# Two early loads issued by ScalarE's queue instead of SyncE's, and exp's table set loaded first

## The chip, the cores and the metric

The kernel runs on the 8 cores of one Trainium2 chip, two sequences of 512 tokens on each core, without traffic between cores. The metric is the device time in microseconds of the slowest core. Each core has TensorE (PE), VectorE (DVE), ScalarE (ACT), GpSimd (POOL) and SyncE (SP), and 16 DMA engines that all its loads and stores share.

## What is computed

x has 16 sequences of 512 tokens and 256 features. A layer norm goes ahead of a Mamba-2 layer and of a feed-forward layer, another one behind each, and both are added to x:

```python
x = x + layernorm(attn(layernorm(x)))      # attn: x + mamba2(x)
x = x + layernorm(ffn(layernorm(x)))       # ffn: ternary W1, W2 and an exact gelu

# mamba2, the part that the loads below feed
zxbcdt = x @ in_proj_w.T                   # z, xBC (768 channels), dt (8 heads)
xBC = silu(einsum('blck,ck->blc', windows, conv_w) + conv_b)     # 4 taps
dt = softplus(dt + dt_bias); A = -exp(A_log); dA = exp(dt * A)
# scan over time with a state of 64 x 128 per head, gate with silu(z),
# rms norm times norm_w, then out_proj_w
```

## The kernel before

A core's 1024 tokens are 8 tiles of 128 (t), taken in pairs (n = 0 to 3); pairs 0 and 1 are the first sequence, 2 and 3 the second. Everything stays in SBUF. The order of the work is written out by hand in one list, ORDER. Each engine runs the steps that it owns in the order of that list and waits on semaphores; a step whose data is late holds all that stands behind it on its engine.

SP issues all loads, one after the other, without waiting (`load`, L491): x's tile 0 (semaphore x_first[0]), tile 1 (x_first[1]), pair 1 (x_ld[1]), w_x's group 0 (1 of 6 blocks of 128 channels, 128 KB), group 1 (2 blocks, 256 KB), cols (small columns: taps, biases, A_log), group 2 (3 blocks, 384 KB), w_z, w_dt, x's pairs 2 and 3, w1, w_out, w2 and b2. A tile of x has 128 KB, a pair 256 KB, w_z and w_out 512 KB each, w1 and w2 1024 KB each.

The steps at the start, by engine:

- DVE: "ln1 first" and "u first" give mean and variance of tiles 0 and 1 one by one (L742 to L746) and normalise them into u (L750); "ln1" and "u" do it for a pair (L729 to L736, L761). POOL computes the power -1/2 between them (L571, L576). "uT lo" (L767) takes the low part of the transposed u; "taps" (L784) adds two or three of the four conv taps.
- PE: "uT" transposes u (L1265, into pT), "conv in" multiplies with w_x's high part (L1302) and low part (L1320). The first three convolution steps are done for the first pair alone ("conv in" 0 to 2); then come "uT" of the later pairs.
- ACT: "uT hi" (L1095) copies the transposed u to its high part uTh; "w hi" (L1076) the high parts of w_x's groups and of w_z; "a log" (L1085) takes exp of A_log from cols; "tap0" and "tap1" (L1106, L1116) take the first taps.
- POOL: constants, "w lo" (L593), the low parts, and "wout scale" (L601), which multiplies w_out by norm_w. Behind "wout scale" on POOL stands the low part of w_z, then the sums of taps.

ACT's functions need a table set. The helper `use` (L1061) loads one where the set changes; exp's set (EXP_LN) is asked for first in "a log". A load ahead of the first copy, which the profile shows under L1095, isn't in the source.

Of the kernel before, what the change touches and what calls it, by code (L numbers as in the profile page):

```python
# [26 lines left out]
EXP_LN, SILU, GELU = "natural_log_exp_and_others", "silu_and_others", "gelu_and_others"  # L27
# [87 lines left out]
def build(nc, x, w_dt, w_x, w_z, w_out, w1, w2, cols, b2, out):  # L115
# [12 lines left out]
    J = 2  # L128
# [13 lines left out]
    xv = x.rearrange("b (s j p) d -> b s p j d", j=J, p=P)  # L142
    ov = out.rearrange("b (i p) d -> b i p d", p=P)

    with ExitStack() as ctx:
        def sb(name, shape, dt=F32):
            return ctx.enter_context(nc.sbuf_tensor(name, shape, dt))
# [4 lines left out]
        def sem(name):  # L152
            return ctx.enter_context(nc.semaphore(name))
# [22 lines left out]
        wx_f = sb("wx_f", [P, CH, KM, P])  # L176
# [24 lines left out]
        X = sb("X", [P, T, DM])  # L201
# [84 lines left out]
        x_first = [sem(f"x_first{j}") for j in range(J)]  # L286
        x_ld = [sem(f"x_ld{n}") for n in range(UN)]
        w_ld = {n: sem(f"{n}_ld") for n in ("wdt", "wx0", "wx1", "wx2", "wz", "wout", "w1", "w2", "cols", "b2")}
# [124 lines left out]
        def run(parts):  # L413
            for name, n in ORDER:
                if name in parts:
                    parts[name](n)
# [71 lines left out]
        @block.sync  # L488
        def _(sy):
            def load(dst, src, done):  # L490
                sy.dma_start(dst, src).then_inc(done, 16)  # L491

            def load_x(n):
                load(X[:, J * n:J * n + J, :], xv[n // 2, n % 2], x_ld[n])

            for j in range(J):
                load(X[:, j, :], xv[0, 0][:, j, :], x_first[j])
            load_x(1)
            load(wx_f[:, 0:1], w_x[:, 0:1], w_ld["wx0"])
            load(wx_f[:, 1:3], w_x[:, 1:3], w_ld["wx1"])  # L500
            load(colp[:], cols, w_ld["cols"])
            load(wx_f[:, 3:6], w_x[:, 3:6], w_ld["wx2"])
            load(wz_f[:], w_z, w_ld["wz"])
            load(wdt_f[:], w_dt, w_ld["wdt"])
            load_x(2)
            load_x(3)
            load(w1_f[:], w1, w_ld["w1"])
            load(wout_f[:], w_out, w_ld["wout"])
            load(w2_f[:], w2, w_ld["w2"])
            for row in (0, 32):  # L510
                load(b2f[row:row + 1], b2, w_ld["b2"])

            def store(t):
                sy.wait_ge(ob_ready, t + 1)
                sy.dma_start(ov[t // TB, t % TB], ob[t % OUTS]).then_inc(out_st[t % OUTS], 16)

            run({"store": store})
            for j in range(OUTS):
                sy.wait_ge(out_st[j], 16 * T // OUTS)
# [3 lines left out]
        def _(pool):  # L523
# [28 lines left out]
            def mask(_):  # L552

                pool.wait_ge(consts, CONSTS)
                sel, far = dlhs[:, 0], drhs[:, 0]
                nc.gpsimd.affine_select(out=far, in_=far.bitcast(F32), compare_op=ALU.is_ge, fill=FAR, base=P,
                                        pattern=[[1, P]], channel_multiplier=-2).then_inc(mask_row, 1)
                nc.gpsimd.affine_select(out=sel, in_=sel.bitcast(F32), compare_op=ALU.is_ge, fill=0.0, base=P,
                                        pattern=[[1, P]], channel_multiplier=-2).then_inc(mask_row, 1)
                pool.wait_ge(mask_row, 2)  # L560
                nc.gpsimd.affine_select(out=sel, in_=sel.bitcast(F32), compare_op=ALU.is_ge, fill=0.0, base=1 - P,
                                        pattern=[[-1, P]], channel_multiplier=2).then_inc(mask_row, 1)
                pool.wait_ge(mask_row, 3)
                for buf, n in ((dlhs, TB), (drhs, NH)):
                    row = buf[:, 0:1].bitcast(F32).to_broadcast([P, n - 1, P])
                    nc.gpsimd.tensor_copy(buf[:, 1:n], row).then_inc(mask_ready, 1)
# [12 lines left out]
            def wdt_low(_):  # L579

                pool.wait_ge(wdt_hi, 1)
                nc.gpsimd.tensor_tensor(wdt[:, :, NH:2 * NH], wdt_f[:], wdt[:, :, 0:NH].bitcast(F32),
                                        ALU.subtract).then_inc(wdt_ready, 1)
# [11 lines left out]
            def wout_scale(_):  # L595

                pool.wait_ge(w_ld["wout"], 16)
                pool.wait_ge(w_ld["cols"], 16)
                for c in range(KI):
                    w = NW.start + c  # L600
                    nc.gpsimd.tensor_scalar(wout_f[:, c, :], wout_f[:, c, :], colp[:, w:w + 1], 0.0, ALU.mult,  # L601
                                            ALU.add).then_inc(wout_scaled, 1)
# [452 lines left out]
        def _(act):  # L1055
            loaded = [None]

            def use(table):

                if loaded[0] != table:  # L1060
                    nc.scalar.preload_act_table_set(table)  # L1061
                    loaded[0] = table

            def wdt_high(_):
                act.wait_ge(w_ld["wdt"], 16)
                act.wait_ge(consts, 3)
                nc.scalar.copy(wdt[:, :, 0:NH], wdt_f[:]).then_inc(wdt_hi, 1)
# [179 lines left out]
            def hidden_hi(i):  # L1247
# [5 lines left out]
                nc.scalar.copy(hh[:, 2 * q:2 * q + 2, :], hf[q % 2][:]).then_inc(hh_ready, 1)  # L1253

            run({"wdt hi": wdt_high, "w hi": w_high, "wout hi": wout_high, "a log": a_log, "abs sum": abs_sum,
                 "uT hi": uT_hi, "tap0": tap0, "tap1": tap1, "silu": silu, "z silu": z_silu, "dt copy": dt_copy, "softplus exp": softplus_exp,
                 "sum exps": sum_exps, "log dt": log_dt, "diff lhs": diff_lhs, "decay": decay, "x token": x_token, "B G copy": b_and_g_copy,
# [294 lines left out]
```

## Time and profile before

| | us |
|---|---|
| median of 3 runs | 144.35 |
| the runs | 144.35, 143.79, 144.87 |
| the profiled execution, its time | 144.39 |
| its span, slowest of 8 cores | 142.5 |
| its spans over the cores | 140.9 to 142.5 |
| PE busy | 121.3 (85%) |
| DVE busy | 117.4 (82%) |
| ACT busy | 106.0 (74%) |
| POOL busy | 96.7 (68%) |

The span goes from the first to the last instruction of a core; the time has some 1.9 us more around it. A row of a timeline gives start, duration, engine, line, operation, what it writes and reads, and in brackets how long the engine had been idle and what ended that.

### The profile page before, as it was taken

The numbers are of one execution on the slowest core, as the hardware profiler recorded it, in microseconds if no ns is written. First come the engines' busy times: TensorE is split into PE (matmuls) and PEld (weight loads), VectorE is DVE, ScalarE is ACT, GpSimd is POOL, SyncE is SP. The second block draws the span as 40 slices with busy tenths as digits, with TensorE's granted clock in tenths as the row PEclk, the third lists the DMA queues.
The fourth block names the chain that finished last, engine by engine and source line by source line (L and its number), as shares of the span: only waits on it lengthen the run. The fifth ranks groups of instructions, "written<-read, shape, count | busy, mean of one in ns | idle before, by whom it ended". The sixth has DMA issues, their size and how long they took to land.

```text
span 142.5 us, 2971 instructions; the slowest of 8 cores (140.9 to 142.5 us)
## 1 busy us (share of the span) xinstructions
PE 121.3 (85%) x937; PEld 99.5 (70%) x937; DVE 117.4 (82%) x258; ACT 106.0 (74%) x202; POOL 96.7 (68%) x131
## 2 busy tenths in 40 slices
PE   0339698978978997799999899999999999999950
PEld 0139466746666754576875597679899999999940
DVE  0751789589799999999979999989989979758983
ACT  3085778999999995899983966858972993896440
POOL 7538229999992794169839999386993893562530
PEclk9999999999999999999999999999999999999997
DMA  3799960000000000000000000000000020002022
GB/s 93 172 293 310 310 213 21 0 2 0 7 2 0 0 5 0 0 0 0 5 0 0 2 5 0 2 5 0 0 5 0 0 74 0 7 0 74 7 74 74
DMA packets 3571, 6.27 MB, mean 44 GB/s; under 512 B 610, under 2 KB 2788, under 8 KB 3300
## 3 DMA queue, kind: packets, MB, share of 16 engines
q1 hardware_dynamic: 3556, 6.08, 14.0%
q8 instruction: 8, 0.13, 0.4%
q14 instruction: 7, 0.06, 0.1%
HBM read 5.03 MB, written 1.05 MB: 43 GB/s over the span
## 4 chain that ended last, share of the span: by engine, by line
PE 40%; ACT 12%; issue 12%; POOL 10%; DMA 10%; DVE 9%; SPq 4%; DVEq 1%; POOLq 0%; ACTq 0%
DMA wout_f<-w_out 10%; PE pZ L1441 8%; PE pC L1463 5%; PE pT L1265 5%; PE pY L1415 5%; SPq L491 4%; PE pG L1403 3%; PE pE L1424 3%; PE pE L1371 3%; DVE acc L784 3%; PE pC L1498 3%; PE pZ L1337 2%; ACT L1061 2%; POOL uTl L698 2%; POOL acc L613 2%
## 5 line engine op out<-in xcount | busy, mean ns | idle before, releaser
L1244 ACT ACTIVATE w_f<-pC,colp 128x256 f32<-128x256 f32 x32 | 13.3, 472 | 5.2 <-PE pC L1463 4.4
L784 DVE SCALAR_TENSOR_TENSOR acc<-pC,colp,acc 128x510 f32<-128x510 f32 (+2 forms) x24 | 16.3, 739 | 0.0
L1463 PE MATMUL pC<-wz_hi,w_t 128*128 128x256 f32 x64 | 16.2, 290 | 0.0
L1463 PE MATMUL pC<-wz_lo,w_t 128*128 128x256 f32 x64 | 15.7, 282 | 0.0
L1061 ACT ACT_TABLE_LOAD x10 | 12.8, 1283 | 0.2
L613 POOL TENSOR_TENSOR acc<-acc,xbc 128x511 f32<-128x511 f32 x10 | 12.6, 1282 | 0.1
L1463 PEld LDWEIGHTS pC<-wz_hi,w_t 128*128 128x128 f32 x64 | 12.2, 191 | 0.2
L1463 PEld LDWEIGHTS pC<-wz_lo,w_t 128*128 128x128 f32 x64 | 12.2, 191 | 0.0
L1172 ACT ACTIVATE R<-pE 128x512 f32<-128x512 f32 x16 | 9.7, 604 | 3.4 <-PE pE L1371 3.3
L1265 PE MATMUL pT<-ident,u 128*128 128x128 f32 x16 | 3.8, 361 | 9.5 <-DVE u L750 5.6
L649 POOL TENSOR_TENSOR wout_f<-xtok,dtdec 128x512 f32<-128x512 f32 x6 | 6.9, 1155 | 6.9 <-PE pE L1424 3.7
L1302 PE MATMUL pC<-uTh,wx_hi 128*128 128x512 f32 (+1 forms) x28 | 11.1, 400 | 0.6 <-DVE acc L784 0.5
L1302 PE MATMUL pC<-uTl,wx_hi 128*128 128x512 f32 (+1 forms) x28 | 10.6, 383 | 0.0
L1415 PEld LDWEIGHTS pY<-xtok,R 128*64 128x64 f32 x256 | 8.1, 138 | 2.7 <-issue 2.5
L1106 ACT ACTIVATE acc<-pC,colp 128x512 f32<-128x512 f32 x11 | 8.6, 780 | 1.9 <-PE pC L1320 1.9
L1498 PE MATMUL pC<-w_t,uTh 128*128 128x256 f32 x40 | 9.9, 284 | 0.0
L672 POOL TENSOR_TENSOR wx_f<-wx_f 128x512 f32<-128x512 f32 x6 | 9.7, 1620 | 0.3
L906 DVE SCALAR_TENSOR_TENSOR R<-R,bg 128x1024 f32<-128x1024 f32 x8 | 9.6, 1216 | 0.3 <-POOL bg L665 0.3
L1265 PEld LDWEIGHTS pT<-ident,u 128*128 128x128 f32 x16 | 2.1, 175 | 11.1 <-issue 7.4
L1441 PE MATMUL pZ<-wout_hi,wx_hi 128*128 128x256 f32 x32 | 9.8, 305 | 0.0
L1498 PE MATMUL pC<-w_t,uTl 128*128 128x256 f32 x40 | 9.8, 279 | 0.0
L698 POOL TENSOR_TENSOR uTl<-w_f,uTh 128x512 fp32r<-128x512 f32 x6 | 7.8, 1295 | 2.6 <-ACT uTh L1253 2.5
(212 smaller groups left out, 443.9 us busy)
## 6 DMA issues: line engine op xcount, KB each, us to landing
w_f<-w SPq DMA_DIRECT2D x2, 1024.0 KB, 14.5
out<-acc SPq DMA_DIRECT2D x8, 128.0 KB, 1.7
X<-x SPq DMA_DIRECT2D x3, 256.0 KB, 9.5
wz_f<-w_z SPq DMA_DIRECT2D x1, 512.0 KB, 7.5
wout_f<-w_out SPq DMA_DIRECT2D x1, 512.0 KB, 13.9
wx_f<-w_x SPq DMA_DIRECT2D x1, 384.0 KB, 6.6
X<-x SPq DMA_DIRECT2D x2, 128.0 KB, 2.5
wx_f<-w_x SPq DMA_DIRECT2D x1, 256.0 KB, 5.6
```

Of the source, the lines that this page charges most:

```text
L613: nc.gpsimd.tensor_tensor(acc[q % RING][:, 1:L], acc[q % RING][:, 1:L], xbc[q // CH][:, q % CH, 1:L], ALU.add).then_inc(tap1_added, 1)
L672: nc.gpsimd.tensor_tensor(xd[t % J][:], t1[:], xd[t % J][:], ALU.add).then_inc(yx_ready, 1)
L698: nc.gpsimd.tensor_tensor(hl[:, 2 * q:2 * q + 2, :], hf[q % 2][:], hh[:, 2 * q:2 * q + 2, :].bitcast(F32), ALU.subtract).then_inc(hl_ready ...
L784: nc.vector.scalar_tensor_tensor(acc[q % RING][:, tap:L], conv_bank(q)[:, 0:L - tap], colp[:, w:w + 1], acc[q % RING][:, tap:L], ALU.mult, ...
L1061: nc.scalar.preload_act_table_set(table)
L1244: nc.scalar.activation(hf[q % 2][:, c, :], pF[q % 2][:, c * HALF:(c + 1) * HALF], ACT.Gelu, bias=colp[:, m:m + 1]).then_inc(gelu_ready, 1)
L1265: return nc.tensor.matmul(dst, src, ident[:], is_transpose=True, start=True, stop=True)
L1302: nc.tensor.matmul(conv_bank(q)[:, half], wx_hi[:, m, c, :], part[:, c, cols], start=first, stop=False)
L1415: last = nc.tensor.matmul(pY[half, cols], R[:, t % TB, h, half], xtok[t % XTOKS][:, cols], start=True, stop=True)
L1441: last = nc.tensor.matmul(pP[:, j * DM:(j + 1) * DM], part[t % J][:, c, :], w[:, c, :], start=(c, k) == (0, 0), stop=(c, k) == (KI - 1, 2))
L1463: last = nc.tensor.matmul(pF[q % 2][:, c2 * HALF:(c2 + 1) * HALF], w1_t[:, c, m * P:(m + 1) * P], part[n % 2][:, c, :], start=(c, k) == (0 ...
L1498: last = nc.tensor.matmul(f_out(n, j), part[:, c, j * P:(j + 1) * P], w2_t[:, c, :], start=False, stop=(c, j) in last_of_bank and part is hl)
```

## The change

Three edits. The load of x's tile 1 and that of w_x's group 0 leave SP's list and are issued by ScalarE, as its first two instructions; SP's other loads keep their order. Behind them ScalarE loads exp's table set, so that the `use(EXP_LN)` in "a log" has nothing left to load. ORDER and all semaphores are unchanged.

```diff
--- before.py
+++ after.py
@@ -493,10 +493,8 @@
             def load_x(n):
                 load(X[:, J * n:J * n + J, :], xv[n // 2, n % 2], x_ld[n])
 
-            for j in range(J):
-                load(X[:, j, :], xv[0, 0][:, j, :], x_first[j])
+            load(X[:, 0, :], xv[0, 0][:, 0, :], x_first[0])
             load_x(1)
-            load(wx_f[:, 0:1], w_x[:, 0:1], w_ld["wx0"])
             load(wx_f[:, 1:3], w_x[:, 1:3], w_ld["wx1"])
             load(colp[:], cols, w_ld["cols"])
             load(wx_f[:, 3:6], w_x[:, 3:6], w_ld["wx2"])
@@ -1061,6 +1059,10 @@
                     nc.scalar.preload_act_table_set(table)
                     loaded[0] = table
 
+            act.dma_start(X[:, 1, :], xv[0, 0][:, 1, :]).then_inc(x_first[1], 16)
+            act.dma_start(wx_f[:, 0:1], w_x[:, 0:1]).then_inc(w_ld["wx0"], 16)
+            use(EXP_LN)
+
             def wdt_high(_):
                 act.wait_ge(w_ld["wdt"], 16)
                 act.wait_ge(consts, 3)
```

`use` is the helper from before: it loads a table set if that isn't the one loaded last.

## Rows read from the trace of the kernel before

**Rows 1.** Cores: span and mean granted clock; cores 0, 3 and 7.
```profile
core 0: 142.5 us, clock 0.993
...
core 3: 142.5 us, clock 0.999
...
core 7: 141.5 us, clock 1.000
```

**Rows 2.** Chain that ended last, core 0: start, duration, what.
```profile
7.25 13.86 DMA wout_f<-w_out
```

**Rows 3.** POOL's timeline, "wout scale", on cores 0, 3 and 7.
```profile
21.20 1.85 POOL L601 TENSOR_SCALAR wout_f<-wout_f,colp 128x256 f32<-128x256 f32 x4 [1.60 <-DMA wout_f<-w_out]
...
20.06 1.84 POOL L601 TENSOR_SCALAR wout_f<-wout_f,colp 128x256 f32<-128x256 f32 x4 [0.36 <-DMA wout_f<-w_out]
...
20.23 1.84 POOL L601 TENSOR_SCALAR wout_f<-wout_f,colp 128x256 f32<-128x256 f32 x4 [2.63 <-DMA wout_f<-w_out]
```

**Rows 4.** DVE's timeline, first conv taps, on cores 0, 3 and 7.
```profile
19.84 2.71 DVE L784 SCALAR_TENSOR_TENSOR acc<-pC,colp,acc 128x510 f32<-128x510 f32 x4
...
19.94 2.71 DVE L784 SCALAR_TENSOR_TENSOR acc<-pC,colp,acc 128x510 f32<-128x510 f32 x4
...
17.85 2.71 DVE L784 SCALAR_TENSOR_TENSOR acc<-pC,colp,acc 128x510 f32<-128x510 f32 x4
```

**Rows 5.** DVE's timeline, statistics of x: core 0, the last row core 3.
```profile
3.41 0.43 DVE L742 BATCH_NORM_STATS2 st<-X 128x6 f32<-128x256 f32 x1 [3.41 <-DMA X<-x]
...
4.21 0.42 DVE L742 BATCH_NORM_STATS2 st<-X 128x6 f32<-128x256 f32 x1
...
6.71 0.75 DVE L729 BATCH_NORM_STATS2 st<-X 128x6 f32<-128x256 f32 x2 [0.40 <-DMA X<-x]
...
14.58 0.75 DVE L729 BATCH_NORM_STATS2 st<-X 128x6 f32<-128x256 f32 x2 [2.79 <-DMA X<-x]
...
16.16 0.75 DVE L729 BATCH_NORM_STATS2 st<-X 128x6 f32<-128x256 f32 x2 [0.30 <-DMA X<-x]
...
8.40 0.75 DVE L729 BATCH_NORM_STATS2 st<-X 128x6 f32<-128x256 f32 x2 [2.20 <-DMA X<-x]
```

**Rows 6.** PE's timeline, core 0: second transposes, of pair 1.
```profile
9.36 1.09 PE L1265 MATMUL pT<-ident,u 128*128 128x128 f32 x4 [2.30 <-DVE u L761]
```

**Rows 7.** SP's timeline, core 0: issues of x and w_x.
```profile
0.80 1.33 SPq L491 DMA_DIRECT2D X<-x  x3
2.17 0.94 SPq L491 DMA_DIRECT2D wx_f<-w_x  x2
```

**Rows 8.** Windows of 1 us, core 0; at the end granted clock, DMA share, GB/s.
```profile
2.00:3.00 1.00, 0.00 (x0) 0.00 (x0) 0.00 (x0) 0.07 (x1) 1.00 (x7) 1.00 0.79 249
3.00:4.00 1.00, 0.00 (x0) 0.00 (x0) 0.51 (x2) 0.00 (x0) 1.00 (x3) 1.00 0.46 138
4.00:5.00 1.00, 0.00 (x0) 0.00 (x0) 0.86 (x5) 0.00 (x0) 0.94 (x3) 1.00 0.62 122
5.00:6.00 1.00, 0.40 (x2) 0.29 (x2) 0.55 (x3) 0.00 (x0) 0.66 (x2) 1.00 0.71 168
...
9.00:10.00 1.00, 0.64 (x3) 0.68 (x4) 0.53 (x2) 0.99 (x3) 0.00 (x0) 1.00 1.01 332
```

**Rows 9.** ACT's timeline, core 0, start of the kernel.
```profile
0.79 1.28 ACT L1095 ACT_TABLE_LOAD   x1 [0.79 <-PEq L1545]
7.09 0.59 ACT L1095 CAST uTh<-pT 128x512 fp32r<-128x512 f32 x1 [5.02 <-PE pT L1265]
7.64 0.41 ACT L1076 CAST wx_hi<-wx_f 128x256 fp32r<-128x256 f32 x1
8.06 1.28 ACT L1061 ACT_TABLE_LOAD   x1
...
9.47 0.60 ACT L1076 CAST wx_hi<-wx_f 128x512 fp32r<-128x512 f32 x1
10.48 0.59 ACT L1095 CAST uTh<-pT 128x512 fp32r<-128x512 f32 x1 [0.40 <-PE pT L1265]
```

## Prediction

> **What bounds the kernel now.** I read the spans of the cores first, because the metric is the slowest of eight [rows 1]. Cores 0 and 3 end at 142.5 us, and the longest of the other six, core 7, at 141.5. All run the same instructions, so the 1.0 us between them comes from something that isn't an instruction. The chain that ended last on core 0 says what: 13.86 us of it are the transfer wout_f<-w_out, released to POOL's scaling of w_out at 21.20 [rows 2, 3].
>
> Two starts then predict a core's end. POOL's scaling (L601) starts at 21.20, 20.06 and 20.23 on cores 0, 3 and 7 [rows 3]. DVE's first conv taps (L784) start at 19.84, 19.94 and 17.85 [rows 4]. Core 7, where the taps are early, ends 141.5 - 20.23 = 121.3 us after POOL's start; core 0 also 142.5 - 21.20 = 121.3. Core 3, where POOL had its data early, ends 142.5 - 19.94 = 122.6 after the taps. By these two constants core 0 would end at 142.5 by POOL and 19.84 + 122.6 = 142.4 by DVE. So the span is, to about 0.1 us, the later of (w_out's start + 121.3) and (first taps + 122.6): no slack from there on, and any shift of these starts goes through one to one.
>
> What sets the first taps differs. On core 3 the second pair of x tiles (x_ld[1]) is there only at 8.40, after DVE stood idle 2.20; on core 0 at 6.71, after 0.40 [rows 5]. On core 0 PE's second transposes (for pair 1) start at 9.36, 2.65 after it [rows 6]; the convolutions stand behind them in PE's order, and ScalarE's first taps behind these. On core 3 all of that runs 1.7 us later and ends in the taps at 19.94. On core 0 x's later pairs are the limit: DVE waits 2.79 us for the third and 0.30 for the fourth, which is there at 16.16; the taps at 19.84 stand behind both in its order [rows 5, 4]. Both limits are landings of loads.
>
> **How the loads run.** SP issues one about every 0.48 us: x's first two tiles and pair 1 from 0.80, w_x's first two groups from 2.17 to 3.11, w_out at 7.25 [rows 7, 2]. At 9 us the engines are full (share 1.01, 332 GB/s). Between 3 and 6 us they are not: 0.46, 0.62, 0.71 and 138, 122, 168 GB/s, though by 3.11 SP has issued 128 + 128 + 256 + 128 + 256 = 896 KB, and between 2 and 5 us only 249 + 138 + 122 = 509 KB have moved [rows 7, 8]. So in the half full stretch there is a backlog, and issue time is not what holds it. Landing also takes longer the later a load stands in the queue: about 5.0 us for pair 1 (1.70 to 6.71) and 13.86 for w_out [rows 5, 2], which waits for the bytes ahead of it.
>
> **The change, part by part.**
>
> *Two issues leave SP.* Ahead of pair 1 SP has one issue less: 0.43 us (start 1.70 to 1.27, from the pace of [rows 7]). w_x's second group, cols and all behind, w_out included, are issued two issues, 2 x 0.48 = 0.95 us, earlier. On w_out and x's pairs 2 and 3 the gain lies between 0 (the queue drains at its own speed, and the total of bytes is the same) and 0.95. The rows are nearer to the lower end, since backlog exists from 3 us on; but some of the unused share between 3 and 6 us may be filled when bytes come from two queues. I take 0.4.
>
> On this the Trainium skill speaks against the change: DMA: Bandwidth & Descriptors, Issuing engines are not separate DMA queues, says that loads started by different engines run on the same 16 DMA engines and interleave, so that only issue time is saved. The backlog row agrees that issue time is cheap here. By that rule the shift of w_out would be near 0 and the sum 144.35.
>
> *Tile 1 of x on ScalarE's queue.* Issued at 0.8 instead of 1.23. DVE starts tile 1's statistics at 4.21, right behind tile 0's, without a wait [rows 5]; it had landed. Gain 0. What it may cost: tile 0 now shares the engines with it. 128 KB at 249 GB/s [rows 8] are 0.5 us, so tile 0 may come up to 0.5 us after 3.41. On core 0 DVE's work on tiles 0 and 1 ends at 6.71 - 0.40 = 6.31 [rows 5]; that becomes 6.8, against pair 1 at 6.71: +0.1, and it then meets the idle 2.79 before pair 2 [rows 5]. Cost to the end 0; if that cover were gone, 0.1.
>
> *w_x's first group on ScalarE's queue.* Issued at about 1.3 instead of 2.17. ScalarE copies it at 7.64, behind uTh at 7.09 [rows 9]. Its reader on PE, the first convolution, stands behind the second transposes, 9.36 [rows 6]. Gain 0 on the path.
>
> *Two issues on ScalarE.* ScalarE has no other work than a table load before 7.09 and sits idle 5.02 us before it [rows 9]. Two issues of 0.43 us (SP's price; ScalarE's own isn't in the trace) and a load of 1.28 from 0.79 end at about 3.0. Even at twice SP's price it is 3.8. Cost 0 with more than 3 us of cover; only above 2.5 us an issue would uTh wait.
>
> *The table.* Before, a first load at 0.79 belongs to the first copy, and exp's comes at 8.06, 1.28 us, ahead of a_pos and w_x's second group at 9.47 [rows 9]. After, exp's set is the first one loaded and the one at 8.06 goes: ScalarE has 1.28 us less to do. What lay behind it moves up: wx_hi's second group by up to 1.28, POOL's wx_lo with it. But ScalarE's next uTh waits 0.40 for PE at 10.48 whatever [rows 9], and that chain comes from pair 1. So gain 0 on the path; what is late next is pair 1 again. As the other bound: the longest that anything behind the load can come forward is the wait that it leaves, and none of [rows 3] and [rows 4] waits for it, so no row offers more.
>
> **Sum.** Core 0: 142.5 less the shift of w_out and of pair 3, 0.4. Core 3: 142.5 less what pair 1 gains. Its issue gives 0.43; against it, it now shares with w_x's first group, which used to stand behind it: 128 KB at the 138 to 168 GB/s of [rows 8] are 0.8 to 0.9 us, if all of it goes ahead; nothing if it only fills unused share. Between -0.43 and +0.5 I take -0.3, as the engines have half their share free there. The slowest core: about 142.5 - 0.35 = 142.15. The profiled execution took 144.39 with 1.9 outside the span, 0.04 from the median of 144.35; so 144.0.
>
> **Rivals.**
> 1. *Hidden or drained anyway (no shift of either landing):* 144.35, between 144.1 and 144.6. For it: the backlog. Against it: the free share.
> 2. *The two queues fill the stretch from 3 to 6 us.* At 300 GB/s it would move 900 KB instead of 138 + 122 + 168 = 428; the missing 470 KB are 1.6 us of landings. Taken whole it gives 142.5 - 1.6 = 140.9 and a time of 142.8; it decides for "faster by over 1%" from a shift of 1.44 us on the slowest core. For it: the share of 0.46 to 0.71 in that stretch. Against it: the backlog doesn't fill it now, so why the engines are half idle isn't known.
> 3. *Slower: pair 1 lands later on the worst core, because w_x's first group overtakes it.* Core 3 has no slack: 8.40 + 0.5 is 143.0, time 144.9; if also tile 0 and 1 hold the worst engine, 0.9 later, 145.3. To be slower by 1% pair 1 would have to land 1.44 us later, at 9.84 on the worst core. For it: core 3 shows how one late engine holds a whole pair. The Trainium skill supports the overtaking: the same page, Queues, rings and completion order, says that a DMA engine takes turns between its queues, a packet of descriptors at a time.
> 4. *The first load stays and exp's is added:* one load of 1.28 more before 7.09, still covered: as the forecast.
>
> **How the numbers follow.** Small gain of 0.1 to 0.9 us (the likeliest, with rival 4): 0.48. Rival 1: 0.22. Rival 2: 0.14, two thirds of it over 1%. Rival 3: 0.16, a third of it over 1%. Which core lags differs from run to run, and the three times span 143.79 to 144.87, so each case is blurred by some 0.4 us. A measurement can tell 1%, 1.44 us, from no change. Faster by over 1%: 0.10; within: 0.84; slower: 0.06. The likeliest case alone reaches from 143.4 to 144.5; the range with the others, leaving about one in ten outside, 142.9 to 145.3.
>
> **What would show it.** Right: two issues on ScalarE before 3 us; one table load less and ScalarE's second w_x copy near 8.5; SP's issue of w_out near 6.3; yet POOL's scaling starts only 0.2 to 0.7 earlier, and the slowest core still ends 121.3 after it or 122.6 after its first taps. The share between 3 and 6 us says between forecast and rival 2: if it goes to 0.9 or more I was too timid. Rival 3 shows as DVE's idle time before pair 1 growing on most cores. Wrong altogether: ScalarE's issues lasting microseconds, uTh at 7.09 waiting for them, or constants other than 121.3 and 122.6.

## The result and the profile after

The changed kernel takes 145.64 us (median of 6 runs, 144.87 to 145.95) against 144.31 for the kernel before (6 runs, 143.79 to 144.87): ratio 1.0105, 95% interval 1.0079 to 1.0131. It is slower by about 1.3 us, where 144.0 had been forecast; the range of 142.9 to 145.3 missed it. Medians here and below are of all executions, while ratios and their intervals leave out the few in a slower state that any kernel shows at times (the profile of run 5 is of such a one), so they are not exactly the quotients of the medians.

The profiled execution took 145.75 us. Its cores differ more than before:

```profile
core 0: 143.4 us, clock 0.989
core 1: 141.3 us, clock 0.994
core 2: 142.3 us, clock 0.996
core 3: 140.9 us, clock 0.999
core 4: 140.3 us, clock 0.992
core 5: 143.9 us, clock 0.989
core 6: 143.4 us, clock 0.999
core 7: 141.2 us, clock 0.988
```

Cores 3 and 4 are at or below the 140.9 us that was the shortest span before; cores 0, 5 and 6 are above the longest, 142.5. The loss is on some cores only, so it must depend on timing. ScalarE's timeline on core 5, the slowest, answers to [rows 9] (lines after the edit have moved by 2):

```profile
0.79 0.41 ACTq L1062 DMA_DIRECT2D X<-x  x1
1.23 0.45 ACTq L1063 DMA_DIRECT2D wx_f<-w_x  x1
1.71 1.28 ACT L1059 ACT_TABLE_LOAD   x1 [1.71 <-PEq L1547]
7.40 0.59 ACT L1097 CAST uTh<-pT 128x512 fp32r<-128x512 f32 x1 [4.41 <-PE pT L1267]
7.88 0.41 ACT L1078 CAST wx_hi<-wx_f 128x256 fp32r<-128x256 f32 x1
9.24 0.22 ACT L1087 ACTIVATE a_pos<-colp 128x16 f32<-128x16 f32 x1 [0.94 <-DMA colp<-cols]
9.36 0.60 ACT L1078 CAST wx_hi<-wx_f 128x512 fp32r<-128x512 f32 x1
13.26 0.59 ACT L1097 CAST uTh<-pT 128x512 fp32r<-128x512 f32 x1 [3.30 <-PE pT L1267]
```

The issues and the load are where the change puts them, over at 3.0, and the load at 8.06 is gone. ScalarE's next step, a log, now waits 0.94 us for cols, so not all of the 1.28 us is gained: over the eight cores the copy of w_x's second group starts at 8.74 in the mean, against 9.46 before. But the second uTh, which waited 0.40 us for PE at 10.48, now waits 3.30 and starts at 13.26. DVE's timeline on core 5 shows where that begins; these rows answer to [rows 5] and [rows 4]:

```profile
3.73 0.43 DVE L740 BATCH_NORM_STATS2 st<-X 128x6 f32<-128x256 f32 x1 [3.73 <-DMA X<-x]
...
8.01 0.75 DVE L727 BATCH_NORM_STATS2 st<-X 128x6 f32<-128x256 f32 x2 [1.39 <-DMA X<-x]
...
10.11 2.21 DVE L759 TENSOR_SCALAR u<-X,mv,rs 128x256 f32<-128x256 f32 x2 [0.22 <-POOL rs L574]
...
21.31 2.70 DVE L782 SCALAR_TENSOR_TENSOR acc<-pC,colp,acc 128x510 f32<-128x510 f32 x4
```

The two instructions that normalise pair 1 take 2.21 us. On core 0 of the kernel before the same two took 0.73:

```profile
8.80 0.73 DVE L761 TENSOR_SCALAR u<-X,mv,rs 128x256 f32<-128x256 f32 x2 [0.22 <-POOL rs L576]
```

POOL's timeline has the other half, first core 5 of the kernel after, then core 0 of the kernel before:

```profile
10.04 1.80 POOL L591 TENSOR_TENSOR wx_lo<-wx_f,wx_hi 128x768 fp32r<-128x768 f32 x1
```

```profile
10.15 3.63 POOL L593 TENSOR_TENSOR wx_lo<-wx_f,wx_hi 128x768 fp32r<-128x768 f32 x2 [1.39 <-ACT wx_hi L1076]
```

After, POOL starts the first wx_lo at 10.04 straight behind pair 1's power, with nothing to wait for, and DVE's u comes 0.07 us later. Its first instruction lasts 1.89 us and ends at about 12.0, when wx_lo has ended (11.84). Before, POOL waited 1.39 us for wx_hi's second group, and wx_lo began 0.6 us after u had ended (8.80 + 0.73 = 9.53). The chain of waits of core 5 after shows what follows (start, duration, what):

```profile
1.24 6.75 DMA X<-x
...
9.37 0.71 POOL rs L574
10.11 1.90 DVE u L759
12.00 0.14 issue
12.14 1.09 PE pT L1267 x4
13.22 3.42 PE pC L1304 x16
...
20.14 0.54 ACT uTh L1097
...
21.31 2.06 DVE acc L782 x3
```

w_out, 13.86 us of the chain before [rows 2], is not on it any more. The first taps start at 21.31; plus the 122.6 us of the prediction that is 143.9, the span of this core. The long u stands on cores 0, 2, 3, 5 and 6 (2.20 to 2.33 us), the four that end last among them. On core 3 pair 1 was early, and 1.6 us of delay cost little: its first taps start at 18.93, and w_out's scaling, which waited for its transfer until 19.77, would have ended the core no sooner than 141.1. Nowhere in the kernel before is it longer than 0.74.

### The profile page after: what moved, and what is told of

Same layout as the page of the kernel before. It is cut to its first block, busy times and chain, and to the rows that moved or that the text cites. A ratio compares the mean times of both kernels' runs of the same rounds, so it can differ in the third digit from the quotient of the medians.

```text
span 143.9 us, 2970 instructions; the slowest of 8 cores (140.3 to 143.9 us)
## 1 busy us (share of the span) xinstructions
PE 121.3 (84%) x937; PEld 100.0 (70%) x937; DVE 120.4 (84%) x258; ACT 104.8 (73%) x201; POOL 96.9 (67%) x131
## 4 chain that ended last, share of the span: by engine, by line
PE 44%; ACT 14%; DVE 12%; issue 12%; POOL 9%; DMA 5%; DVEq 1%; POOLq 0%; SPq 0%; ACTq 0%
PE pZ L1443 8%; PE pT L1267 5%; PE pC L1465 5%; DMA X<-x 5%; PE pY L1417 5%; DVE acc L782 4%; PE pG L1405 3%; PE pC L1304 3%; PE pE L1426 3%; PE pE L1373 3%; PE pC L1500 3%; ACT xbc L1118 3%; ACT L1059 2%; PE pZ L1339 2%; POOL uTl L696 2%
```

## The experiments

Theory C says that the early table load lets wx_lo collide with u of pair 1. Theory L is rival 3 of the prediction: pair 1 lands later because it shares the engines with ScalarE's queue, and that is the loss. The experiments ran on other chips, 1 to 8 on one, 9 to 11 on a second and 12 on a third. The kernel before takes 143.4 to 144.0 us there, so ratios are compared, each against the kernel before beside it.

**1. The change without its early table load.**

```diff
-            use(EXP_LN)
```

> The change without its early table load: two loads on ScalarE's queue, exp's table loaded in a log as before. Theory C (collision: the early table lets w_x's second group be copied 1.3 us sooner, POOL's first wx_lo then starts together with DVE's u of pair 1, whose two instructions take 2.2 us instead of 0.73): wx_lo starts near 10 again, u of pair 1 stays at 0.73 on nearly every core, time 143.8 to 144.6, no slower than before. Theory L (landing: pair 1 shares the DMA engines with the loads of ScalarE's queue and lands 0.5 to 1.3 us later on half of the cores, and that alone makes the time): pair 1 is late on some cores and the time stays at 145.2 to 145.8.

143.75 us against 143.61, ratio 1.0007 (0.9989 to 1.0025). The loss is gone with the load's new place. Core 2 is the telling one, as pair 1 is nearly as late there as on core 5 of the change. DVE's and POOL's timelines:

```profile
7.86 0.75 DVE L727 BATCH_NORM_STATS2 st<-X 128x6 f32<-128x256 f32 x2 [1.08 <-DMA X<-x]
...
9.95 0.74 DVE L759 TENSOR_SCALAR u<-X,mv,rs 128x256 f32<-128x256 f32 x2 [0.22 <-POOL rs L574]
...
10.56 1.82 POOL L591 TENSOR_TENSOR wx_lo<-wx_f,wx_hi 128x768 fp32r<-128x768 f32 x1 [0.65 <-ACT wx_hi L1077]
```

POOL waits 0.65 us for wx_hi, wx_lo starts behind u's second instruction, and u takes 0.74. The core ends at 141.9 instead of 143.9. A late pair 1 alone doesn't cost the 2 us.

**2. The whole change, with POOL's first wx_lo held until u of pair 1 is done.**

```diff
                 pool.wait_ge(whi_ready, n + 2)
+                if n == 0:
+                    pool.wait_ge(u_ready, 2 * J)
```

> The whole change, and POOL's first wx_lo also waits until u of pair 1 is done. Theory C: u of pair 1 takes 0.73 us on all cores, wx_lo starts right behind it, and the time is 143.6 to 144.3. Theory L: pair 1 is as late as in the change, the time stays at 145.2 to 145.8.

143.98 against 143.61, ratio 1.0029 (1.0012 to 1.0046). No long u on any core. Core 7, with pair 1 at 7.70:

```profile
9.79 0.73 DVE L761 TENSOR_SCALAR u<-X,mv,rs 128x256 f32<-128x256 f32 x2 [0.22 <-POOL rs L574]
...
10.67 1.82 POOL L593 TENSOR_TENSOR wx_lo<-wx_f,wx_hi 128x768 fp32r<-128x768 f32 x1 [0.92 <-DVE u L761]
```

Taking the overlap away and leaving all else brings 1.0110 (run 5, the change on this chip) down to 1.0029. Some 0.3% stays, small but outside its interval.

**3. The collision without any moved load:** in the kernel before, the copy of w_x's second group goes ahead of a log and its table load.

```diff
-    ("a log", 0), ("w hi", 1),
+    ("w hi", 1), ("a log", 0),
```

> The kernel before with one swap in the order: w hi of w_x's second group ahead of a log, so ahead of the table load; all loads on SP's queue. Theory C: wx_lo starts near 8.8, on top of u of pair 1, which takes 2.2 us on most cores; the time is 144.8 to 146. Theory L: no load is moved, pair 1 lands as before, the time stays at 144.3.

144.81 against 143.61, ratio 1.0059 (1.0025 to 1.0092). Slower, with all loads on SP. The long u is on two cores, 2 and 3, and they are the last to end (142.4 both; the others 140.2 to 141.5). Core 2:

```profile
8.98 2.20 DVE L761 TENSOR_SCALAR u<-X,mv,rs 128x256 f32<-128x256 f32 x2 [0.22 <-POOL rs L576]
...
8.91 1.80 POOL L593 TENSOR_TENSOR wx_lo<-wx_f,wx_hi 128x768 fp32r<-128x768 f32 x1
```

I had expected it on most cores. On five of the others ScalarE waits 0.2 to 0.7 us for w_x's second group, and on all six wx_lo starts after u's second instruction has started.

**4. The early table load alone.**

```diff
+            use(EXP_LN)
+
             def wdt_high(_):
```

> The kernel before with exp's table loaded first and nothing else, all loads on SP's queue. Theory C: a log still waits for cols (landing 8.2 to 9.9 here), so wx_lo starts 0.1 to 0.7 us earlier than before and meets u of pair 1 only on cores whose pair 1 lands late; time 144.3 to 145.2. Theory L: as before, 144.3. If the two queues are needed for the loss, it stays at 144.3 under both.

144.34 against 143.61, ratio 1.0034 (1.0008 to 1.0060). Again two cores with the long u, 5 and 7 (2.35 and 2.32 us), ending at 142.1 and 141.9, while six cores end between 139.9 and 141.9. Two queues aren't needed for a loss; they make it larger.

**5. The change again, on the chip of runs 1 to 8.**

> The changed kernel once more, beside the runs of the kernel before on one chip. Theory C: u of pair 1 takes over 2 us on three to six cores, only on those where POOL's wx_lo starts before u's second instruction; ratio 1.007 to 1.013, against 1.000 to 1.003 for the same loads without the early table or with the wait. Theory L: the same ratio, but the cores that end last need not be those with the long u.

145.43 against 143.44, ratio 1.0110 (1.0069 to 1.0150; the medians behind the ratio are 145.02 and 143.43), as on the first chip. In its profile u of pair 1 takes 2.20 us or more on all eight cores, where three to six had been expected.

**6 to 8. What the queues do to the landings:** the kernel before profiled on the same chip, tile 1 alone moved, and w_x's group 0 alone moved, the last two with the table load in its old place.

```diff
# run 7
-            for j in range(J):
-                load(X[:, j, :], xv[0, 0][:, j, :], x_first[j])
+            load(X[:, 0, :], xv[0, 0][:, 0, :], x_first[0])
...
+            act.dma_start(X[:, 1, :], xv[0, 0][:, 1, :]).then_inc(x_first[1], 16)
# run 8
-            load(wx_f[:, 0:1], w_x[:, 0:1], w_ld["wx0"])
...
+            act.dma_start(wx_f[:, 0:1], w_x[:, 0:1]).then_inc(w_ld["wx0"], 16)
```

> A profile of the kernel before on the same chip. Both theories: no long u of pair 1; tile 0 is there at 2.9 to 3.5 us, 0.5 earlier than with two queues; pair 1 at 5.8 to 7.0, 0.3 to 0.6 earlier. w_out's start, if the two issues fewer on SP gained something, is later here than the mean of 19.2 of the run without the early table; if they gain nothing it is the same within 0.3.

> Only x's tile 1 on ScalarE's queue, table as before. If tile 0 lands later because it shares the engines with tile 1, tile 0 is there at 3.5 to 3.9 us on most cores, as with both loads moved, and pair 1 near 6.5 or later. If it was w_x's group, tile 0 stays near 3.1.

> Only w_x's group 0 on ScalarE's queue, issued at 0.8 there, table as before. It then runs beside tile 0. If any second stream beside tile 0 delays it: tile 0 at 3.4 to 3.9 us. If only tile 1's bytes do: 3.1. Pair 1, which used to be ahead of it in the queue, lands 0.3 to 0.8 us later than in the kernel before.

Their one time each is 143.58, 143.65 and 143.69. The starts that hang on the landings, means over the eight cores from the timelines of DVE (tile 0, pair 1) and POOL (w_out's scaling), and from windows of 1 us the KB moved between 3 and 6 us:

| | tile 0 | pair 1 | w_out's scaling | KB, 3 to 6 us |
|---|---|---|---|---|
| kernel before (6) | 3.12 | 6.48 | 19.62 | 487 |
| tile 1 moved (7) | 3.64 | 6.45 | 19.33 | 544 |
| w_x's group 0 moved (8) | 3.74 | 7.21 | 19.63 | 490 |
| both, no early table (1) | 3.73 | 6.98 | 19.17 | 550 |

Either load on the second queue puts tile 0 back by 0.5 to 0.6 us. Only w_x's group puts pair 1 back, by 0.7. In runs 6 and 7 no core waits for pair 1, as DVE is busy with tiles 0 and 1 until then, so those two starts show only that it had landed by that time; in run 8 seven cores wait for it. On core 7, pair 1 in run 6 and in run 8:

```profile
7.01 0.75 DVE L729 BATCH_NORM_STATS2 st<-X 128x6 f32<-128x256 f32 x2
```

```profile
7.92 0.75 DVE L728 BATCH_NORM_STATS2 st<-X 128x6 f32<-128x256 f32 x2 [1.15 <-DMA X<-x]
```

With both moved, w_out comes 0.45 us sooner. These are means of one execution each; differences of 0.2 us mean little.

**9. w_out ahead of w1, in the kernel before.**

```diff
-            load(w1_f[:], w1, w_ld["w1"])
             load(wout_f[:], w_out, w_ld["wout"])
+            load(w1_f[:], w1, w_ld["w1"])
```

> The kernel before with w_out loaded ahead of w1. If a core ends at the later of (w_out's scaling + 121.3) and (first taps + 122.6), this takes w_out's term away: scaling starts 1 to 2 us earlier, near 18, and every core's span is its first taps + 122.6; on the profile of before on this chip that would be 140.5 to 141.5 us, so the time falls by 0.2 to 0.5. If the constants only happened to fit, the time stays.

143.62 against 144.00, ratio 0.9972 (0.9948 to 0.9996): faster by a little, the only kernel of the study that is. POOL's and DVE's timelines on core 5:

```profile
18.55 1.84 POOL L601 TENSOR_SCALAR wout_f<-wout_f,colp 128x256 f32<-128x256 f32 x4
...
18.81 2.70 DVE L784 SCALAR_TENSOR_TENSOR acc<-pC,colp,acc 128x510 f32<-128x510 f32 x4
```

POOL waits for no transfer any more, and 18.81 + 122.6 = 141.4 is the span. The term of w_out was real, and no more than 0.4 us was to be had from it, as the taps stand right behind.

**10 and 11. x's pairs 2 and 3 ahead of w_z, w_out ahead of w1, wx_lo held as in 2:** first on the kernel before, then on the change.

```diff
-            load(wz_f[:], w_z, w_ld["wz"])
-            load(wdt_f[:], w_dt, w_ld["wdt"])
             load_x(2)
             load_x(3)
-            load(w1_f[:], w1, w_ld["w1"])
+            load(wdt_f[:], w_dt, w_ld["wdt"])
+            load(wz_f[:], w_z, w_ld["wz"])
             load(wout_f[:], w_out, w_ld["wout"])
+            load(w1_f[:], w1, w_ld["w1"])
```

> All loads on SP, table as before; x's pairs 2 and 3 ahead of w_z, w_out ahead of w1, and POOL's first wx_lo behind u of pair 1. By the same two terms both limits move: DVE's idle time before pair 2 goes, first taps start 0.7 to 1.4 us earlier, near 17.3, w_out's scaling near 18: spans near 139.8 to 140.3, time 142.2 to 142.8, ratio 0.990 to 0.995. Against it: w_z lands 1.7 us later and holds ScalarE ahead of its first taps.

> The same order of loads and the same wait on top of the change (two loads on ScalarE's queue, early table). Theory C: without the collision the change neither gains nor loses much, so within 0.3 per cent of the same order on one queue. Theory L (pair 1 lands 0.3 to 0.6 later with two queues, and once the later loads are out of the way this shows): 0.3 to 0.6 us slower than the same order on one queue.

145.95 and 145.79 against 144.00, ratios 1.0124 (1.0098 to 1.0150) and 1.0131 (1.0097 to 1.0166). A miss, and by what its expectation names as the case against it. ScalarE on core 0 of run 10:

```profile
10.59 0.84 ACT L1078 CAST wx_hi<-wx_f 128x768 fp32r<-128x768 f32 x1
14.98 1.05 ACT L1078 CAST wz_hi<-wz_f 128x1024 fp32r<-128x1024 f32 x1 [3.55 <-DMA wz_f<-w_z]
15.94 0.77 ACT L1108 ACTIVATE acc<-pC,colp 128x512 f32<-128x512 f32 x1
```

w_z's copy holds the first taps behind it: DVE's start at 19.57 in the mean of the eight cores, against 18.43 in run 9. On cores 0, 2 and 5 another 1.1 to 1.3 us come on top, with a lower granted clock (last section). The two runs don't differ between themselves, so here one queue or two is the same.

**12. The change with 2's wait and 9's order.**

> The change with POOL's first wx_lo behind u of pair 1 and w_out ahead of w1; x's pairs and w_z keep their place. Theory C and the two terms: no long u, scaling off the limit, every span is first taps + 122.6, ratio 0.995 to 0.999, as w_out first on one queue alone. If pair 1's later landing on two queues has a price once w_out is out of the way (theory L), the ratio is 1.000 to 1.004.

144.06 against 143.64, ratio 1.0013 (0.9978 to 1.0048). The middle lies in the range that had been expected for a price of two queues (1.000 to 1.004), not in that for none (0.995 to 0.999), but the interval holds both, and the 0.3% of run 2 too; it doesn't decide whether pair 1's later landing has a small price of its own.

## Why the prediction was wrong

**The step that failed** is *The table*. It said that the load's removal moves up "wx_hi's second group by up to 1.28, POOL's wx_lo with it", and took the gain as 0 and named no cost: the only bound it looked for was how far something behind the load could come forward. It never asked what wx_lo would then run beside. An instruction that starts sooner on POOL met DVE's u of pair 1 and made it 1.5 us longer (2.21 against 0.73), on the chain that decides the end. The load that was taken away had been keeping the two apart. Runs 1 and 2 show it from both sides (no early table: 1.0007; table, but wx_lo held: 1.0029), run 3 makes the same collision by an order alone (1.0059).

The row stands with a rule of the Trainium skill: SBUF — State Buffer, Who interferes with whom, says that a DVE instruction in a mode that uses two ports contends with GpSimd for a shared pair of them, that the one which issues first holds the pair for its whole instruction while the other is blocked fully, and that tensor_scalar, which u is, can enter such a mode. This case's traces agree in the main. On core 5 u's first instruction, on core 3 its second, lasts until wx_lo is over. Where u's instruction has a head start of 0.2 us (core 1), u keeps its 0.73 and wx_lo takes 1.89. They don't agree for starts that lie closer: see the last section. No run shows the port itself.

**The sum for pair 1 had its sign wrong in the mean of the cores.** "Between -0.43 and +0.5 I take -0.3": with both loads moved and nothing else, pair 1 came 0.50 us later (6.98 against 6.48), the upper end; in the change itself it is 0.48 (7.02 against 6.54). These are means over the cores. The latest core, which the sum was about, lay at 8.01 after and 8.40 before on the first chip, and at 7.86 in run 1 and 7.01 in run 6 on the second, so one execution each doesn't settle it. Rival 3 had this mechanism, that w_x's first group overtakes it, and run 8 shows it (+0.73). But alone it isn't the loss: run 1 has it in full at 1.0007. Its part is to bring u later, to where wx_lo waits ready: u starts with pair 1's power, and the later that is, the more surely wx_hi's second group is there first. That fits what the early table costs, 0.34% on one queue (run 4) and, with run 1 beside run 5, about 1.0% on two: its long u stands on two cores in run 4, on five of eight in the change and on all eight in run 5.

**What held.** The two constants: with 121.3 behind w_out's scaling and 122.6 behind the first taps, the spans of the kernel after come out within 0.2 us on six of eight cores (core 5: 143.9; on core 3 the rule gives 141.5 and the span is 140.9), and within 0.4 us on all but two cores in the profiles of runs 1 to 4 and 6 to 9. Tile 1's landing was worth nothing (its statistics start at 4.42 in the mean in run 7, at 4.45 in run 6, as the wait for it that goes is made up by tile 0's delay), tile 0 came up to 0.6 us later and was absorbed as costed, two issues on ScalarE were covered. The term of 0.4 us for w_out had the right size (19.17 against 19.62, run 1 against run 6), but it never reached the end, because the first taps became the later of the two. Its reason was only half right: on two issues fewer it took SP's issue of w_out to come up to 0.95 us sooner, near 6.3; it comes at 7.04 in the mean of the eight cores, against 7.59 before, 0.55 sooner.

**Rival 2**, that two queues fill the stretch from 3 to 6 us, came true in part. The windows of core 0 after:

```profile
3.00:4.00 1.00, 0.00 (x0) 0.00 (x0) 0.38 (x1) 0.00 (x1) 1.00 (x3) 1.00 1.01 256
4.00:5.00 1.00, 0.00 (x0) 0.00 (x0) 0.82 (x5) 0.00 (x0) 0.73 (x3) 1.00 0.97 90
5.00:6.00 1.00, 0.20 (x1) 0.23 (x2) 0.62 (x3) 0.00 (x0) 0.79 (x2) 1.00 0.81 163
```

256 + 90 + 163 = 509 KB, against 428 on the same core before [rows 8]. In the mean of the eight cores it is 543 KB against 421, and the share of the engines is 1.01 against 0.73 (it is rough, and can come out above 1). The sign that the prediction had named for this rival, a share of 0.9 or more, is there on seven of eight cores; the gain is not, as only some 120 of its 470 KB came. By the table of runs 6 to 8, one execution each, it is tile 1 on the second queue that brings them. Why the engines move so few bytes at such a share is open; it wasn't tried. Rival 1, no shift of either landing, is out as well.

**The chances.** 0.06 for slower by over 1% came from rival 3 alone and asked of it 1.44 us by itself. A collision was no case of the sum at all.

## What to carry to other kernels

When an edit lets an instruction on POOL or DVE start sooner, list what the other of the two does in its new place, above all if both wait for the same release: a saving of 1.28 us off the path cost 1.3 us on it. A stall that looks idle may be what keeps two instructions apart; here one wait of POOL for DVE's u undoes most of the loss. A load that is moved to a second queue can overtake those of the first, as w_x's group did pair 1: put there only what is needed sooner than what it passes. And where a core's end is the later of two starts plus constants, work on the one that is later, and only as far as the next.

## What the runs showed that I had not expected

A DVE instruction of 0.41 us that starts 0.07 us after a POOL instruction of 1.80 lasts 1.89, and POOL's isn't slowed (1.80 with the overlap, 1.82 to 1.83 without). Which of the two is blocked can't be told from starts that lie close. On core 0 of the kernel after, u is on record 0.06 us ahead of wx_lo, and is blocked all the same: its first instruction takes 2.01 us. On core 1 u's second instruction is some 0.2 us ahead (8.44 + 0.33 = 8.77 against 8.95), and there it is wx_lo that takes longer:

```profile
9.52 2.33 DVE L759 TENSOR_SCALAR u<-X,mv,rs 128x256 f32<-128x256 f32 x2 [0.22 <-POOL rs L574]
9.58 1.80 POOL L591 TENSOR_TENSOR wx_lo<-wx_f,wx_hi 128x768 fp32r<-128x768 f32 x1
...
8.44 0.73 DVE L759 TENSOR_SCALAR u<-X,mv,rs 128x256 f32<-128x256 f32 x2
8.95 1.89 POOL L591 TENSOR_TENSOR wx_lo<-wx_f,wx_hi 128x768 fp32r<-128x768 f32 x1 [0.56 <-ACT wx_hi L1078]
```

In run 10 on core 0, PE stood idle 2.29 us before pair 3's transposes at 19.78, and its granted clock fell behind it. Windows, the last three columns granted clock, DMA share and GB/s:

```profile
16.00:18.00 2.00, 1.49 (x7) 0.88 (x6) 0.61 (x2) 2.00 (x5) 0.00 (x0) 1.00 0.95 320
18.00:20.00 2.00, 0.22 (x1) 0.22 (x2) 0.96 (x2) 2.00 (x5) 0.81 (x3) 0.91 0.81 303
20.00:22.00 2.00, 2.00 (x8) 1.71 (x8) 2.00 (x4) 1.62 (x3) 2.00 (x4) 0.50 0.23 95
```

From 1.00 the granted clock goes to 0.50, the lower of its two levels (1.2 GHz), after the stretch with 0.22 us of matmul. That stretch alone doesn't explain it: on core 1 of the same run PE stood idle 2.53 us before the same transposes, the window from 18 to 20 us has no matmul at all, and the granted clock stays at 1.00. On core 0 the constant doesn't hold: 19.64 + 122.6 would be 142.2, and the core ends at 143.3. A rule "start plus constant" is good as long as the stretch behind it keeps its clock.
